# GNN stack on one Trainium2 core: register loads of nine words a tile in place of 24, unpacked by register operations

## The chip, the cores and the metric

The kernel runs on one core of a Trainium2 chip. Its engines are TensorE (PE, with PEld for its weight loads), VectorE (DVE), ScalarE (ACT), GpSimd (POOL) and SyncE (SP). Each has a sequencer that takes the instructions of its own stream in order, hands the big ones to the engine, and carries out register operations, branches and register loads itself; the trace lists those under DVEq, PEldq and so on. The metric is the device time of one execution, in microseconds.

## The reference, cut to what matters

Four graph networks run one after the other on 3,125 nodes with 256 features and 100,000 edges sorted by target; each is added to its input and normalised.

```python
edge_index = jnp.stack([src, dst])
x = _layernorm(x + _L0_gnn_ref(x, edge_index, ...))   # four GCN convolutions
x = _layernorm(x + _L1_gnn_ref(x, edge_index, ...))   # attention, a selective scan, a gate
x = _layernorm(x + _L2_gnn_ref(x, ...))               # three relational layers
x = _layernorm(x + _L3_gnn_ref(x, src, dst, ...))     # attention, 2 heads
```

The first two and the last use the edges only through how many edges lead from node to node. So the kernel first counts them into a dense table of 3,200 x 3,200 (the adjacency), and later stages read that table. The change lies in this counting.

## The kernel before

The stages run one behind the other, with a barrier between them. The counting is done twice near the start. `adjacency` counts by target: 25 tiles of 128 target nodes, each cut into 8 groups of 16 targets (`PER` = 8). `first_target_tile` counts the first target tile by relation: 8 tiles of 8 pairs of targets. Both have the same loops.

The edges lie in 782 chunks of 128. A group needs the chunks `first` to `first + 4 * count`, in `count` batches of 4 chunks; `before` is the number of batches ahead of it, from which ring slots and semaphore values follow. Since the graph is data, the three numbers are found on the chip by `edge_tables`, which writes them as whole numbers into `g.groups`, one row of three words for each of 264 groups (L292 to L294).

At the head of every tile DVE and PE each run `groups_of`: one register load of 24 words (3 for each of 8 groups, L2752), then register operations (`max` with 0 and copies, L2757 and L2758). Then come the tile's 8 groups. For each batch DVE makes two tables of zeros and ones: `mine` (L495, or L357 in the second count), `low` (L498, L360) and `high` (L501, L363); PE multiplies them in four matmuls that add into a PSUM bank (L545, L410). There are two ring slots (`RING` = 2): DVE's wait for a free slot stands ahead of `mine`, PE's wait for `high` ahead of its matmuls. Within a batch DVE's sequencer waits for `mine` ahead of `high`, so that it comes to the next batch while `high` still runs.

At the start of a group PE clears the bank by a matmul with zeros (L540, L405). Between groups PE also turns and sums the tile before (L555, L560, L562), ACT copies the counts out (L602, L610) and SP stores them (L628 to L638). In `adjacency` DVE's stream is one loop body for all tiles; PE's holds two tiles a turn.

A register load on a sequencer stands in line like everything else: what follows in that stream is not issued until the words are there.

Of the kernel before, what the change touches and what calls it, by code (L numbers as in the profile page):

```python
# [4 lines left out]
F32, BF16, F16, I32 = mybir.dt.float32, mybir.dt.bfloat16, mybir.dt.float16, mybir.dt.int32  # L5
ALU, ACT, AX = mybir.AluOpType, mybir.ActivationFunctionType, mybir.AxisListType
# [6 lines left out]
C = -(-E // P)  # L13
# [12 lines left out]
NG = NP // GD  # L26
PER = P // GD
# [6 lines left out]
NOWHERE = 788  # L34
PIECES = 3
NPAIR = P // 2
NONE = 2.0 ** 13


# [97 lines left out]
def edge_tables(nc, g, src, dst, kind):  # L137
# [6 lines left out]
    with Phase(nc, "edge") as ph:  # L144
# [15 lines left out]
        span = ph.sb("span", [H, 3, 2])  # L160
        flat = ph.sb("flat", [1, 2, NG + NPAIR])
        work = ph.sb("work", [1, 5, NG + NPAIR])
        tiles = ph.sb("tiles", [1, 5, T])
        psum = [ph.ps(f"t{k}", [P, 2 * BANK]) for k in range(3)]
        pend = ph.ps("pend", [2 * CT, P])
        dram_ends = nc.dram_tensor("ends_rows", (2, W), F32).ap()
        dram_span = nc.dram_tensor("span_rows", (2, NG + NPAIR), F32).ap()
        s_fill, s_in, s_val, s_end, s_T, s_Tc, s_st, s_row, s_v, s_io, s_sp, s_fl = ph.sems(
# [12 lines left out]
        def _(sp):  # L181
# [14 lines left out]
            with nc.allow_non_contiguous_dma(reason="400 numbers"):  # L196
                for k in range(2):
                    sp.dma_start(dram_span[k, 0:NG].rearrange("(h q) -> q h", q=H), span[:, 0:2, k]).then_inc(s_st, 16)
                    sp.dma_start(dram_span[k, NG:].rearrange("(q o) -> q o", o=1), span[0:NPAIR, 2, k:k + 1]).then_inc(s_st, 16)
            sp.wait_ge(s_st, 80)  # L200
# [20 lines left out]
        def _(dve):  # L221
# [37 lines left out]
            first, count, total, ones, upto = (work[:, k, :] for k in range(5))  # L259
# [29 lines left out]
            v(nc.vector.tensor_scalar(steps_t, steps_t, float(AHEAD + 1), None, ALU.max))  # L289
            for a, b in ((0, NG), (NG, NG + NPAIR)):  # L290
                v(nc.vector.tensor_tensor_scan(total[:, a:b], ones[:, a:b], count[:, a:b], 0.0, ALU.mult, ALU.add))
            nc.vector.tensor_copy(g.groups[:, :, 0], first)  # L292
            nc.vector.tensor_copy(g.groups[:, :, 1], count)
            nc.vector.tensor_tensor(g.groups[:, :, 2], total, count, ALU.subtract)  # L294


def whole(v, nc, x, size):
# [7 lines left out]
def first_target_tile(nc, g, later):  # L305

    W = CT * P
    NB = NPAIR // PER
    with Phase(nc, "own0") as ph:
# [23 lines left out]
        def _(dve):  # L333
# [12 lines left out]
            dve.wait_ge(s_flag, 1)  # L346
            nc.vector.tensor_scalar(g.tile_base[:, 0:1], flag[:, :], NONE, -float(HALF), ALU.mult, ALU.add)
            nc.vector.tensor_copy(few[:, :], flag[:, :]).then_inc(s_few, 1)
            dve.wait_ge(s_num, 1)
            regs = tile_registers(dve, "pair")  # L350
            slot_of = lambda a, slot: a[:, bass.ds(slot, 1)]

# [15 lines left out]
            with dve.Fori(0, NB, 1) as t:  # L368
                for k, (first, count, before) in enumerate(groups_of(nc, dve, g, t + T, regs)):
                    with dve.Fori(0, count, 1) as j:  # L370
                        batch(t * PER + k, first, before, j)
# [77 lines left out]
def adjacency(nc, g):  # L449

    with Phase(nc, "adj") as ph:
# [31 lines left out]
        def _(dve):  # L483
            nc.vector.memset(far[:, :], 2.0 ** 100).then_inc(s_v, 1)
            dve.wait_ge(s_io, 1)
            nc.vector.tensor_copy(num1[:, :, :], numi[:, :, :]).then_inc(s_num, 1)
            dve.wait_ge(s_num, 1)
            regs = tile_registers(dve, "group")
            slot_of = lambda a, slot: a[:, bass.ds(slot, 1)]

# [15 lines left out]
            with dve.Fori(0, T, 1) as t:  # L506
                for k, (first, count, before) in enumerate(groups_of(nc, dve, g, t, regs)):
                    with dve.Fori(0, count, 1) as j:
                        batch(t * PER + k, first, before, j)
# [2232 lines left out]

def tile_registers(eng, name):

    return ([eng.alloc_register(f"{name}{k}") for k in range(3 * PER)],
            [eng.alloc_register(f"{name}_before{k}") for k in range(PER)])


def groups_of(nc, eng, g, t, regs):

    loaded, counted = regs
    eng.reg_load(loaded, g.groups[0:1, bass.ds(t * PER, PER), :].rearrange("o n k -> o (n k)"))  # L2752
    why = "made by edge_tables within these bounds"
    most = -(-C // Q)
    spans = []
    for k in range(PER):
        eng.reg_alu(counted[k], loaded[3 * k + 2], 0, ALU.max)  # L2757
        first, count, before = eng.snap(loaded[3 * k]), eng.snap(loaded[3 * k + 1]), eng.snap(counted[k])  # L2758
        spans.append((nc.s_assert_within(first, 0, C - 1, skip_runtime_bounds_check_because=why),
                      nc.s_assert_within(count, 1, most, skip_runtime_bounds_check_because=why),  # L2760
                      nc.s_assert_within(before, 0, NG * most, skip_runtime_bounds_check_because=why)))
    return spans


# [173 lines left out]
def program(nc, x, src, dst, kind, noise, gcn, local, ssm, mix, rel, last, out):  # L2938
    ctx = ExitStack()
    with ctx:  # L2940
        g = Shared()

        def sb(name, shape, dt=F32):
            return ctx.enter_context(nc.sbuf_tensor(f"g_{name}", shape, dt))

        def dram(name, shape, dt=F32):
            return nc.dram_tensor(name, shape, dt).ap()

        g.ident = sb("ident", [P, P])
        g.ones = sb("ones", [P, P])  # L2950
        g.zeros = sb("zeros", [P, BANK], BF16)
        g.numbers = sb("numbers", [P, NP], F16)
        g.ones16 = sb("ones16", [P, 1], BF16)
        g.group_number = sb("group_number", [P, NG])
        g.key_lo = sb("key_lo", [P, CT * P], F16)
        g.key_hi = sb("key_hi", [P, CT * P], F16)
        g.key_group = sb("key_group", [P, CT * P], F16)
        g.groups = sb("groups", [1, NG + NPAIR, 3], I32)
        g.few = sb("few", [1, 1])
        g.tile_first, g.tile_steps, g.tile_shared = (sb(f"tile_{n}", [1, T]) for n in ("first", "steps", "shared"))  # L2960
        g.tile_base = sb("tile_base", [P, T])
        g.lanes = sb("lanes", [P, P, Q], F16)
        g.low_tiles = sb("low_tiles", [1, 1], I32)
        g.outdeg = sb("outdeg", [P, T])
        g.dsts = sb("dsts", [P, CT * P], F16)
        g.rows = sb("rows", [P, CT * P], I32)
        g.spans = sb("spans", [1, T, 5], I32)
        g.turns = sb("turns", [1, 1], I32)
        g.ident16 = sb("ident16", [P, P], BF16)
        g.strips_before = sb("strips_before", [1, 32], I32)  # L2970
        g.indeg = sb("indeg", [P, T])
        g.dinv = sb("dinv", [P, T])
        g.rank = sb("rank", [P, T], I32)
        g.adj = dram("adj", (NP, NP))
        g.strips = dram("strips", (2 * NP, NP), BF16)
        g.absent = dram("absent", (NP, NP), BF16)
        g.near = dram("near", (NP, REL * P), BF16)
        xs = [dram(f"x{n}", (NP, D)) for n in range(4)]
        raw, silu_z = dram("in_raw", (2, P, NP)), dram("in_silu_z", (2, P, NP))
        hl, ym = dram("h_local", (NP, D)), dram("y_sorted", (NP, D))  # L2980


        g.waited = ctx.enter_context(nc.semaphore("waited"))
        g.pool_sems = [ctx.enter_context(nc.semaphore(f"pool_dma{n}")) for n in range(36)]

        def clear():

            free = nc.free_semaphores
            nc.all_engine_barrier(sems_to_clear=range(min(free), max(free) + 1))

        g.clear = clear

        def stage(f, *args):
            f(nc, g, *args)
            clear()

        def graph(nc, g, later):
            constants(nc, g)
            edge_tables(nc, g, src, dst, kind)
            adjacency(nc, g)  # L3000
            later.counts = later.sb("counts", [P, T, REL * P], BF16)
            first_target_tile(nc, g, later)

        with Phase(nc, "rank") as ph:
            ranking = Ranking(nc, g, ph, noise)
            ph.stored = ph.sem("stored")
            graph(nc, g, ph)
            load_x(nc, g, x, xs[0], ph)
            ranking.keys()
            gcn_stack(nc, g, xs[0], ranking, *gcn, xs[1])  # L3010
            nc.sync.wait_ge(ph.stored, 16)
        clear()
        stage(local_branch, xs[1], *local, hl, ssm[0], raw, silu_z)
        stage(mamba, raw, silu_z, *ssm[1:], ym)
        stage(mixed_branches, xs[1], hl, ym, *mix, xs[2])
        stage(relational_stack, xs[2], *rel, xs[3])
        last_attention(nc, g, xs[3], *last, out)
# [34 lines left out]
```

## Time and profile before

| | us |
|---|---|
| median of three timed runs | 8249.09 (8238.42 to 8252.1) |
| the profiled execution, its time | 8173.91 |
| its span, first to last instruction | 8172.3 |
| `adjacency`, from the first register load to the last tile's end | about 578 |
| `first_target_tile` with what stands around it | about 181 |

The profiled execution was 0.9% below the median of the timed runs. In the views, a bracket behind a row is the time for which the engine sat idle ahead of it and what ended that; "issue" is idle time in which the engine waited for nothing that the profile shows, its own sequencer not having come that far.

### The profile page before, as it was taken

To read this page: it belongs to the slowest core of one execution; us is meant where nothing else is said; L and a number is where in the kernel's file an instruction comes from. 1 tells how busy PE (TensorE), PEld (TensorE's weight loads), DVE (VectorE), ACT (ScalarE), POOL (GpSimd) and SP (SyncE) were. 2 spreads that over 40 slices of the span, in tenths; PEclk is the share of its full clock that TensorE was granted. 3 is DMA by queue.
4 is the path that set the end of the run, shared out by engine and by line. 5 is a ranking of instruction groups with operands and counts; after the bars stand their busy time and mean duration, and the time that the engine had idled before them with its cause. 6 is when DMAs were issued, how large, how long until landed. Compare 5 with 4: busy or idle time off the path is not lost. (4 is left out here: it accounts for less than half of the span.)

```text
span 8172.3 us, 85767 instructions
## 1 busy us (share of the span) xinstructions
PE 4409.9 (54%) x18652; PEld 2330.1 (29%) x18653; DVE 4316.7 (53%) x6172; ACT 1679.3 (21%) x2539; POOL 2045.7 (25%) x2132
## 2 busy tenths in 40 slices
PE   4786565207886255276755566555557344431384
PEld 2353464102222022163422233222234111110121
DVE  7777474889997599325422233222223111126895
ACT  1363111105553322134200011000111000010252
POOL 0000000400000000100265555565444666640000
PEclk8998687659998577698867788677778566665797
DMA  1351664424443356324445445555445444443343
GB/s 38 119 202 52 211 231 141 151 89 135 137 135 111 110 209 251 110 67 161 173 149 156 141 158 166 151 154 157 131 141 159 139 136 137 135 139 116 126 137 108
DMA packets 490550, 1157.96 MB, mean 142 GB/s; under 512 B 63716, under 2 KB 293145, under 8 KB 470326
## 3 DMA queue, kind: packets, MB, share of 16 engines
q1 hardware_dynamic: 327970, 599.79, 22.2%
q0 software_dynamic: 135824, 448.21, 18.7%
q10 hardware_dynamic: 26676, 109.04, 3.6%
q8 instruction: 32, 0.52, 0.0%
q14 instruction: 48, 0.39, 0.0%
HBM read 888.71 MB, written 268.11 MB: 142 GB/s over the span
## 5 line engine op out<-in xcount | busy, mean ns | idle before, releaser
L2440 POOL DMA_INDIRECT rel1s_rows<-rel_table,rel1s_at x644 | 619.8, 962 | 551.5 <-issue 224.5
L2440 POOL DMA_INDIRECT rel0s_rows<-rel_table,rel0s_at x644 | 619.6, 962 | 487.5 <-issue 228.5
L2440 POOL DMA_INDIRECT rel2s_rows<-rel_table,rel2s_at x644 | 618.8, 961 | 368.4 <-issue 284.0
L1574 PE MATMUL gatx_acc<-gatx_w,gatx_feat 128*65 128x400 f32 x1600 | 581.9, 507 | 175.1 <-DVE gatx_w L1487 175.1
L2545 PE MATMUL rel2s_acc<-rel2s_rows,rel2s_hot 128*128 x732 | 345.2, 492 | 413.0 <-issue 394.9
L1841 POOL DMA_INDIRECT mixa_y<-y_sorted,g_rank x25 | 23.8, 952 | 1742.3 <-PEq L79 1734.9
L2545 PE MATMUL rel1s_acc<-rel1s_rows,rel1s_hot 128*128 x732 | 302.4, 444 | 254.2 <-issue 220.5
L1527 ACT ACTIVATE gatx_w<-gatx_w,gatx_s 128x800 f32<-128x800 f32 x400 | 362.8, 954 | 352.0 <-DVE gatx_w L1479 349.4
L2545 PE MATMUL rel0s_acc<-rel0s_rows,rel0s_hot 128*128 x732 | 298.9, 440 | 248.8 <-issue 204.9
L1479 DVE SCALAR_TENSOR_TENSOR gatx_w<-gatx_t,gatx_s 128x800 f32 (+1 forms) x400 | 407.9, 1078 | 1.2 <-ACT gatx_t L1521 1.2
L1487 DVE SCALAR_TENSOR_TENSOR gatx_w<-gatx_w,gatx_adj 128x1600 f32<-128x1600 f32 x200 | 370.0, 1852 | 0.0
L2027 PE MATMUL mamb_acc<-mamb_st,g_ident 128*128 128x512 f32 (+1 forms) x448 | 254.5, 734 | 209.0 <-DVE mamb_st L2018 209.0
L1355 DVE CUSTOM_DVE_ANT_0 gatm_junk<-gatm_srow,gatm_gone 128x3200 bf16<-128x3200 f32 x100 | 343.2, 3487 | 43.0 <-DMA gatm_gone<-absent 38.7
L1574 PEld LDWEIGHTS gatx_acc<-gatx_w,gatx_feat 128*65 128x65 f32 x1600 | 205.8, 138 | 548.0 <-DVE gatx_w L1487 306.0
L1574 PE MATMUL latx_acc<-latx_w,latx_feat 128*65 128x400 f32 x800 | 291.0, 507 | 111.0 <-DVE latx_w L1487 110.9
L545 PE MATMUL adj_acc<-adj_high,adj_low 128*128 x1196 | 289.4, 369 | 97.0 <-DVE adj_high L501 90.4
L2548 PE MATMUL rel2s_acc<-rel2s_rows,rel2s_hot 128*128 x732 | 243.9, 333 | 101.4 <-issue 98.4
L501 DVE TENSOR_TENSOR adj_high<-adj_num,adj_mine 128x1600 f16 x299 | 294.4, 985 | 0.0
L2548 PE MATMUL rel1s_acc<-rel1s_rows,rel1s_hot 128*128 x732 | 225.5, 308 | 55.2 <-issue 53.6
L2548 PE MATMUL rel0s_acc<-rel0s_rows,rel0s_hot 128*128 x732 | 223.1, 305 | 52.2 <-issue 50.2
L2545 PEld LDWEIGHTS rel2s_acc<-rel2s_rows,rel2s_hot 128*128 x732 | 88.9, 121 | 557.8 <-issue 535.1
L842 PE MATMUL agg_acc<-agg_split,agg_strip 128*128 128x192 bf16 (+1 forms) x2500 | 234.8, 252 | 0.1
(593 smaller groups left out, 8711.0 us busy)
## 6 DMA issues: line engine op xcount, KB each, us to landing
mamb_bc<-dbc SPq DMA_DIRECT2D x64, 1600.0 KB, 6.7
agg_strip<-strips SPq DMA_DIRECT2D x100, 800.0 KB, 5.9
gatx_adj<-adj SPq DMA_DIRECT2D x200, 400.0 KB, 3.0
adj<-adj_counts SPq DMA_DIRECT2D x25, 1600.0 KB, 7.1
latx_adj<-adj SPq DMA_DIRECT2D x100, 400.0 KB, 3.0
rel_table<-rel0p_prod POOLq DMA_DIRECT2D x25, 1536.0 KB, 5.4
rel_table<-rel0s_prod ACTq DMA_DIRECT2D x25, 1536.0 KB
rel_table<-rel1s_prod ACTq DMA_DIRECT2D x25, 1536.0 KB
```

The source lines that it names most:

```text
L501: nc.vector.tensor_tensor(slot_of(high, slot).rearrange("p a k n q -> p (a k) n q"), num1[:, :, :].unsqueeze(1).to_broadcast([P, Q // 2, W ...
L545: last = nc.tensor.matmul(bank[:, 0:W16], low[:, bass.ds(slot, 1), :, i].rearrange("p a n -> p (a n)"), high[:, bass.ds(slot, 1), i // 2, ...
L842: last = nc.tensor.matmul(acc[u][:, 0:W], strip[u][:, s * P:(s + 1) * P], split[:, s, :], start=False, stop=False)
L1355: last = nc.vector.tensor_tensor_reduce(out=junk[:, h, :], in0=srow[:, h, :], in1=gone[u][:, :], scale=1.0, scalar=-3e38, op0=ALU.subtract ...
L1479: last = nc.vector.scalar_tensor_tensor(w[u][:, h, :], t1[:, at, bass.ds(c, WIDE)], s08[:, bass.ds(s, 1), at], t2[:, at, bass.ds(c, WIDE)] ...
L1487: nc.vector.scalar_tensor_tensor(w[u][:, :, :], w[u][:, :, :], 1.0, adj[u][:, :].unsqueeze(1).to_broadcast([P, 2, WIDE]), ALU.min, ALU.mul ...
L1527: last = nc.scalar.activation(w[u][:, h, :], w[u][:, h, :], ACT.Exp, bias=s02[:, bass.ds(s, 1), heads(k) + h])
L1574: last = nc.tensor.matmul(acc[k][h][b][:, :], feat[u][:, h * 65:(h + 1) * 65], w[u][:, h, b * J:(b + 1) * J], start=False, stop=False)
L2027: last = nc.tensor.matmul(acc[:, a:b], ident[:, :], st[s % 2][:, a:b], start=False, stop=s == S - 1)
L2440: pool.indirect_dma_start(rows[:, u, k, :], None, table, bass.IndirectOffsetOnAxis(ap=at[:, n:n + 1], axis=0)).then_inc(s_in[u], 16)
L2545: ins = nc.tensor.matmul(bank[:, :], to, row[:, 0:2 * D], start=start and k == 0, stop=False)
L2548: last = nc.tensor.matmul(bank[:, D:2 * D], to, row[:, 2 * D:3 * D], start=False, stop=False)
```

## The change

`g.groups` now has one row for each of the 33 tiles, of nine words: for each of the 8 groups `count * 1024 + first` in one word, and the `before` of the first group. `edge_tables` packs them in one operation and writes the `before` by another, in place of three. `groups_of` loads nine words and works the numbers out by register operations: `first` by a mask, `count` by a shift, each group's `before` as a running sum.

```diff
@@ -34,6 +34,7 @@
 NOWHERE = 788
 PIECES = 3
 NPAIR = P // 2
+FIRSTS = 1024
 NONE = 2.0 ** 13
 
 
@@ -289,9 +290,9 @@
             v(nc.vector.tensor_scalar(steps_t, steps_t, float(AHEAD + 1), None, ALU.max))
             for a, b in ((0, NG), (NG, NG + NPAIR)):
                 v(nc.vector.tensor_tensor_scan(total[:, a:b], ones[:, a:b], count[:, a:b], 0.0, ALU.mult, ALU.add))
-            nc.vector.tensor_copy(g.groups[:, :, 0], first)
-            nc.vector.tensor_copy(g.groups[:, :, 1], count)
-            nc.vector.tensor_tensor(g.groups[:, :, 2], total, count, ALU.subtract)
+            by_tile = lambda a: a.rearrange("o (t q) -> o t q", q=PER)
+            nc.vector.scalar_tensor_tensor(g.groups[:, :, 0:PER], by_tile(count), FIRSTS, by_tile(first), ALU.mult, ALU.add)
+            nc.vector.tensor_tensor(g.groups[:, :, PER], by_tile(total)[:, :, 0], by_tile(count)[:, :, 0], ALU.subtract)
 
 
 def whole(v, nc, x, size):
@@ -2742,23 +2743,30 @@
 
 def tile_registers(eng, name):
 
-    return ([eng.alloc_register(f"{name}{k}") for k in range(3 * PER)],
+    return ([eng.alloc_register(f"{name}{k}") for k in range(PER + 1)],
+            [eng.alloc_register(f"{name}_first{k}") for k in range(PER)],
+            [eng.alloc_register(f"{name}_count{k}") for k in range(PER)],
             [eng.alloc_register(f"{name}_before{k}") for k in range(PER)])
 
 
 def groups_of(nc, eng, g, t, regs):
 
-    loaded, counted = regs
-    eng.reg_load(loaded, g.groups[0:1, bass.ds(t * PER, PER), :].rearrange("o n k -> o (n k)"))
+    loaded, first, count, before = regs
+    eng.reg_load(loaded, g.groups[0:1, bass.ds(t, 1), :].rearrange("o n k -> o (n k)"))
+    eng.reg_alu(before[0], loaded[PER], 0, ALU.max)
+    for k in range(PER):
+        eng.reg_alu(first[k], loaded[k], FIRSTS - 1, ALU.bitwise_and)
+        eng.reg_alu(loaded[k], loaded[k], 10, ALU.logical_shift_right)
+        eng.reg_alu(count[k], loaded[k], 1, ALU.max)
+        if k:
+            eng.reg_alu(before[k], before[k - 1], count[k - 1], ALU.add)
     why = "made by edge_tables within these bounds"
     most = -(-C // Q)
     spans = []
     for k in range(PER):
-        eng.reg_alu(counted[k], loaded[3 * k + 2], 0, ALU.max)
-        first, count, before = eng.snap(loaded[3 * k]), eng.snap(loaded[3 * k + 1]), eng.snap(counted[k])
-        spans.append((nc.s_assert_within(first, 0, C - 1, skip_runtime_bounds_check_because=why),
-                      nc.s_assert_within(count, 1, most, skip_runtime_bounds_check_because=why),
-                      nc.s_assert_within(before, 0, NG * most, skip_runtime_bounds_check_because=why)))
+        spans.append((nc.s_assert_within(eng.snap(first[k]), 0, C - 1, skip_runtime_bounds_check_because=why),
+                      nc.s_assert_within(eng.snap(count[k]), 1, most, skip_runtime_bounds_check_because=why),
+                      nc.s_assert_within(eng.snap(before[k]), 0, NG * most, skip_runtime_bounds_check_because=why)))
     return spans
 
 
@@ -2955,7 +2963,7 @@
         g.key_lo = sb("key_lo", [P, CT * P], F16)
         g.key_hi = sb("key_hi", [P, CT * P], F16)
         g.key_group = sb("key_group", [P, CT * P], F16)
-        g.groups = sb("groups", [1, NG + NPAIR, 3], I32)
+        g.groups = sb("groups", [1, (NG + NPAIR) // PER, PER + 1], I32)
         g.few = sb("few", [1, 1])
         g.tile_first, g.tile_steps, g.tile_shared = (sb(f"tile_{n}", [1, T]) for n in ("first", "steps", "shared"))
         g.tile_base = sb("tile_base", [P, T])
```

For one tile and engine the code states, before, 8 `max` and 24 copies (`snap`); the build packs them, on DVE, into four packed rows (named ISA in the order, FUSED_REGOPS in the trace). After, it states 8 masks, 8 shifts, 9 `max`, 7 additions and 24 copies, 56 in all; on DVE nine of them stand alone (REGISTER_ALU) and 47 are packed into ten rows with 2, 3, 3, 3, 3, 3, 3, 8, 10 and 9 results.

DVE at the head of a tile of `adjacency`, before: ISA is a packed row of register operations, the last four rows belong to the first batch.

```order
L506 ISA
L2752 TENSOR_LOAD g_groups
L2757 ISA x4
L508 UNCONDITIONAL_BRANCH
L508 ISA
L495 ISA x2
L495 SCALAR_TENSOR_TENSOR adj_mine<-g_key_group,g_group_number,g_key_hi 128x4
```

The same place now; where rows are left out, the pair of L2758 and L2759 stands seven more times.

```order
L507 ISA
L2755 TENSOR_LOAD g_groups
L2756 REGISTER_ALU
L2758 REGISTER_ALU
L2759 ISA
...
L2769 ISA
L2767 ISA
L509 UNCONDITIONAL_BRANCH
L509 ISA
L496 ISA x2
L496 SCALAR_TENSOR_TENSOR adj_mine<-g_key_group,g_group_number,g_key_hi 128x4
```

Between the load and the first `mine` there stood seven rows without the branch's own; now there are 22, fifteen of them more than before.

PE at the head of a tile in its loop, before.

```order
L478 ISA
L2752 REGISTER_ALU
L2752 TENSOR_LOAD g_groups
L2757 REGISTER_ALU
L2758 ISA x8
L540 MATMUL adj_acc<-g_zeros 128x400
```

The same place now.

```order
L479 ISA
L2755 TENSOR_LOAD g_groups
L2756 REGISTER_ALU
L2759 ISA x8
L2768 ISA x8
L541 MATMUL adj_acc<-g_zeros 128x400
```

On PE eight packed rows are added between the load and the first matmul; the `REGISTER_ALU` ahead of the load is gone.

DVE in a batch of the second and each later group, before.

```order
L508 ISA
L495 ISA x2
L495 SCALAR_TENSOR_TENSOR adj_mine<-g_key_group,g_group_number,g_key_hi 128x4
L498 ISA
L498 TENSOR_TENSOR adj_low<-g_lanes,g_key_lo 128x512
```

The same place now.

```order
L509 ISA
L496 ISA x2
L496 REGISTER_ALU
L496 SCALAR_TENSOR_TENSOR adj_mine<-g_key_group,g_group_number,g_key_hi 128x4
L499 ISA
L499 TENSOR_TENSOR adj_low<-g_lanes,g_key_lo 128x512
```

One register operation more stands in each such batch, ahead of `mine`: the build now spreads the addresses of this step over one more row.

## Rows read from the trace of the kernel before

**Rows 1.** Stretches (us): length, busy us and instructions by engine, PEclk, DMA share, GB/s.

```profile
72.00:650.00 578.00, 421.05 (x2988) 244.71 (x2988) 447.17 (x897) 249.37 (x319) 0.00 (x0) 0.91 0.40 136
650.00:831.00 181.00, 106.90 (x500) 54.49 (x498) 128.04 (x274) 44.87 (x70) 2.12 (x1) 0.83 0.05 18
```

**Rows 2.** Groups by line, 60 to 660 us, DVE: count, busy us, mean ns, idle before.

```profile
L495 DVE SCALAR_TENSOR_TENSOR adj_mine<-g_key_group,g_group_number,g_key_hi x299 | 66.1, 221 | 129.2 <-issue 85.4 <-PE adj_acc L545 37.6
...
L294 DVE TENSOR_TENSOR g_groups<-edge_work 1x264 int32<-1x264 f32 x1 | 0.5, 483 | 0.0
```

**Rows 3.** Timeline of the second tile's head: start us, us, then DVE's rows.

```profile
145.37 0.98 DVE L501 TENSOR_TENSOR adj_high<-adj_num,adj_mine 128x1600 f16 x1
148.92 0.22 DVE L495 SCALAR_TENSOR_TENSOR adj_mine<-g_key_group,g_group_number,g_key_hi  x1 [2.57 <-issue]
```

**Rows 4.** The same head in PE's timeline.

```profile
150.53 0.51 PE L540 MATMUL adj_acc<-g_zeros 128*128 128x400 bf16 x1 [2.95 <-issue]
151.01 0.49 PE L545 MATMUL adj_acc<-adj_high,adj_low 128*128 x1
```

**Rows 5.** Line 2752 in three stretches: ns min/median/max, first and last start us.

```profile
L2752 DVEq TENSOR_LOAD <-g_groups x10: 1599/1604/1882, 72.1 to 383.5; - x10
...
L2752 DVEq TENSOR_LOAD <-g_groups x15: 1981/2074/2177, 402.7 to 631.2; - x15
...
L2752 DVEq TENSOR_LOAD <-g_groups x8: 1599/1602/1605, 673.2 to 809.0; - x8
```

**Rows 6.** Register operations by line: DVE at one head, PE at one head, DVE 402-650.

```profile
L2757 DVEq FUSED_REGOPS  x4: 201/204/214, 147.4 to 148.1; - x4
...
L2758 PEldq FUSED_REGOPS  x8: 41/41/47, 456.2 to 456.9; - x8
...
L508 DVEq ALU_OP  x121: 40/40/40, 402.1 to 647.1; - x121
...
L508 DVEq FUSED_REGOPS  x120: 58/58/65, 405.8 to 645.7; - x120
```

**Rows 7.** Other register loads: one word, then five (L2933), rows 0 to 4.

```profile
L967 DVEq TENSOR_LOAD <-g_low_tiles x1: 325/325/325, 829.5 to 829.5; - x1
...
L2933 DVEq TENSOR_LOAD <-g_spans x1: 601/601/601, 5160.0 to 5160.0; - x1
L2933 DVEq TENSOR_LOAD <-g_spans x1: 1202/1202/1202, 5167.9 to 5167.9; - x1
L2933 DVEq TENSOR_LOAD <-g_spans x1: 1195/1195/1195, 5254.1 to 5254.1; - x1
L2933 DVEq TENSOR_LOAD <-g_spans x1: 1195/1195/1195, 5346.8 to 5346.8; - x1
L2933 DVEq TENSOR_LOAD <-g_spans x1: 601/601/601, 5419.6 to 5419.6; - x1
```

**Rows 8.** Stretches around a DVE load of the middle part, columns as in rows 1.

```profile
452.10:453.20 1.10, 1.10 (x8) 0.65 (x7) 0.56 (x1) 0.00 (x0) 0.00 (x0) 1.00 0.83 332
453.20:454.20 1.00, 1.00 (x9) 0.64 (x7) 0.00 (x0) 0.39 (x1) 0.00 (x0) 1.00 0.00 0
```

**Rows 9.** DVE's waits, 60 to 831 us: us in total, times, longest us.

```profile
DVE adj_mine L495 <- issue: 85.4, 75, 3.8
DVE adj_mine L495 <- PE adj_acc L545: 37.6, 40, 1.9
DVE own_mine L357 <- issue: 25.0, 24, 3.3
...
DVE own_mine L357 <- PE own_acc L410: 11.6, 13, 1.3
```

**Rows 10.** One stretch at the lower clock, and PE's timeline before and in it.

```profile
459.30:462.70 3.40, 3.40 (x20) 2.07 (x19) 2.60 (x5) 1.61 (x2) 0.00 (x0) 0.50 1.01 321
...
457.50 0.88 PE L545 MATMUL adj_acc<-adj_high,adj_low 128*128 x4 [0.21 <-issue]
...
461.26 1.54 PE L545 MATMUL adj_acc<-adj_high,adj_low 128*128 x4
```

## The prediction

> **What bounds the kernel now.** I read the stretches first, then the groups by line, then the timeline across one tile's head, then the sequencers' own rows. The two counts take 578 and about 181 us of the span [rows 1]; nothing else uses `groups_of`, and the stages stand behind barriers, so what a tile gains or loses here moves the end of the kernel by as much. In the first count DVE is busy for 447 of 578 us [rows 1]. Its idle time is nearly all in front of `mine`: 129.2 us, of which 85.4 us end by "issue" and 37.6 us by PE's matmuls [rows 2].
>
> The timeline shows where the issue time is. The last `high` of a tile starts at 145.37 and lasts 0.98 us; the next tile's first `mine` starts at 148.92, after 2.57 us of idle engine [rows 3]. PE stands still at the same head for 2.95 us and starts its first counting matmul at 151.01 [rows 4]. So neither engine covers the other's head: both load the same row, and PE then needs DVE's first `high`, which ended at about 150.5 (148.92 and the 1.6 us of a batch). A tile's head is on the path on both engines, 33 times.
>
> Inside the head the load takes 1.60 us in the first ten tiles and in the second count, and 2.07 us in fifteen tiles between [rows 5]. There the copy of the table of absent edges to memory runs at the same time: in the head at 452 us the DMA engines are 0.83 busy during the first half of the load and idle during the second [rows 8]. Behind the load come four packed rows of 204 ns whose starts lie 0.23 us apart (147.4 to 148.1) [rows 6], 0.94 us together; then the first batch's own address operations.
>
> **The change part by part.** Three things change at each head, one in each batch, one once.
>
> *The load.* It fetches 9 words in place of 24. One word took 0.325 us on DVE [rows 7], 24 took 1.60. By these two alone a word costs (1.60 - 0.325) / 23 = 0.055 us and 9 words 0.77. But the loads of five words say that the count does not decide alone. Rows 0 to 4 of that table took 0.60, 1.20, 1.20, 1.20 and 0.60 us [rows 7]: one row in four takes half the time of the others. A row there is 20 bytes long, so every fourth starts on a multiple of 16 bytes and the three between do not; a row of 24 words is 96 bytes, a multiple of 16 in every tile. I read this as: a load that starts on such a place takes four words at a time, any other takes its words singly. Then 24 words are six steps of 1.60 / 6 = 0.27 us, five aligned words are a step of four and one word (0.60), and five words that are not aligned cost 1.20 / 5 = 0.24 us each. The new row of nine words is 36 bytes: again only every fourth starts on a multiple of 16. In 24 of 33 tiles the load should take between 1.20 + 4 x (1.20 - 0.325) / 4 = 2.07 and 9 x 0.24 = 2.16 us, I take 2.1, which is 0.5 more than now; in nine (tiles 0, 4, ... 32) 0.60 and another step of 0.27, which is 0.87, or 0.73 less. The slowing by the copy to memory, 0.47 us, I leave as it is; its end is early in the load.
>
> *The register operations on DVE.* Nine stand alone at 40 ns [rows 6] and the same 0.03 us between rows that the packed rows show (0.235 - 0.204): 0.64 us. Ten packed rows hold 47 results. A row of three results takes 58 to 65 ns, 0.02 us a result; the rows of eight take 0.025 a result [rows 6]. Seven small rows with 20 results by the first price are 0.40, three large ones with 27 by the second 0.69, ten gaps 0.31. Sum 2.04 in place of 0.94: 1.10 us more. With the low price throughout it is 0.96, with the high one 1.22. Nothing covers it: the operations need the words and the first batch needs the results.
>
> *The register operations on PE.* Eight packed rows of 41 ns start 0.10 us apart (456.2 to 456.9) [rows 6]; eight more make 0.8 us. The load changes as on DVE, by +0.5 or -0.73.
>
> *The head.* DVE's becomes longer by 0.5 + 1.10 = 1.6 us in 24 tiles and by 0.37 in nine; PE's by 1.3 and 0.07. In the fifteen tiles of the middle PE waits for DVE's first `high`, and DVE decides. In the others PE comes up to 1.1 us later than that `high`, since the longest of DVE's waits for PE is 1.9 us and their mean 37.6 / 40 = 0.94 [rows 9]; there the smaller number counts in part, and I take 1.4. The sum: 11 tiles of the middle at 1.6 are 17.6, 13 others at 1.4 are 18.2, nine aligned at 0.3 are 2.7: 38.5 us more.
>
> *The batch.* In groups 2 to 8 one more operation stands ahead of `mine`, 0.07 us of sequencer time. While DVE is still at `high` it is hidden. Where `mine` waits for its slot, it comes behind the wait and is paid. The waits are 75 + 40 + 24 + 13 = 152 [rows 9]; without the 33 heads 119 remain, which makes 8.4 us at most; I take 8, and 0 as the other end.
>
> *The clock.* Behind a head PE's granted clock stands at the lower level (0.50, 1.2 GHz) for a stretch of 3.40 us in the example, and a batch that took 0.88 us takes 1.54 [rows 10]. A head in which PE rests longer can make such stretches longer. A second stretch costs two batches of 0.66 more, less what DVE hides: about 1 us in a tile. I take 4 us in all, with 0 and 15 as bounds.
>
> *The table.* `edge_tables` writes in two operations what took three; the one of 264 elements takes 0.48 us [rows 2]. About 0.5 us less, once.
>
> Together 38.5 + 8 + 4 - 0.5 = 50 us. On the profiled execution's 8173.9 that is 8224; on the median of the timed runs, 8249.1, it is 8299. Span and time differ there by under 2 us, so the sum can be moved from one to the other. With the low price of operations (-4.6 us), no cost in the batches and none by the clock it is +34; with the high price (+4), 15 us by the clock and a slower load under the copy to memory in eleven tiles (0.25 each) it is +68.
>
> **The rivals.**
>
> *The load costs by the word, wherever it starts.* This is the case that ends on the other side of slower. Place: the load at each of the 66 heads. Price: 0.77 us, as above, so 0.83 less than now. DVE's head then grows by 1.10 - 0.83 = 0.27, PE's shrinks by 0.03. About 0.15 a tile is left, 5 us, and the batches' 8 us: +12 us, 8261, no change that can be told. It decides from a load under about 1.0 us in every tile, where DVE's head grows by less than 0.5. For it speaks that one word and 24 words fit a line; against it that five words took 0.60 and 1.20 with nothing changed but the row.
>
> *The load costs much more by the word.* Priced by the dearest word in the rows, 0.24 us, 15 words fewer are 3.6 us, each head loses 2.5, 33 heads 82, and the batches' 8 us leave 8175. It needs a load that falls by over 1.6 us a tile, which is all that it takes now: 24 such words would be 5.8 us and were 1.60 [rows 5, 7]. 3 in 100. The Trainium skill, "Runtime: NRT & Kernel Launch", section "Instruction fetch mechanics", states such a price, about 200 ns for each register, in bulk too; by it the kernel would take about 8194. The trace does not agree: its 24 words took 67 ns each.
>
> *The wait for a slot swallows the longer head.* DVE waits for PE ahead of its third batch in many tiles, 37.6 + 11.6 us in all [rows 9]. If PE's head did not grow, DVE's growth would vanish there. It does grow, by eight packed rows and the same load, so this takes back at most what I took by using 1.4. If it took back all 49 us, +0 to +10 us would be left.
>
> *The clock goes down for good.* If after the longer rest each head is followed by two stretches at 1.2 GHz, 33 tiles lose about 1 us more and the sum is 50 - 4 + 33 = 79: 8328. For it speaks that a stretch at the lower clock already follows the head as it is [rows 10]; against it that PE's rest of 2.95 us [rows 4] grows by 1.3 only, less than a half.
>
> **How the numbers follow.** The forecast, +34 to +68, gets 72 in 100. The load by the word gets 13 and lands within the bound; the dear word gets 3 and ends faster; the swallowing wait gets 4, the clock 8. The bound of a measurement is about 0.2%, 16.5 us here. Slower by more than that: 72 + 8 and a little of the others, 81 in 100; within: 15; faster: 4. The likeliest is 8299. The range reaches down to take in the load by the word, 8255, and up to 8325, short of the clock's full price.
>
> **What would show it.** In the changed kernel's trace the load's row should show two kinds, about 2.1 and about 0.87 us, in the order one short, three long; a single duration near 0.8 makes the rival right, and a single one near 2.1 makes my reading of the start wrong. Nine single operations of 40 ns and ten packed rows should span about 2.0 us behind it on DVE, and PE's packed rows 1.6 us. DVE's idle time ahead of the first `mine` should be about 4.2 us where it was 2.57, and about 2.9 in every fourth tile. The number of waits within tiles should stay and their mean grow by under 0.1 us. The busy times of `low`, `high` and the matmuls should not move, and neither should any stage behind 831 us; if one does, places in memory have changed something that I have not counted.

## The result

The changed kernel took 8296.9 us (median of ten runs, 8275.3 to 8346.7), the kernel before on the same chip 8233.0 (8197.8 to 8272.7). The ratio of the means is 1.0092, with a 95% interval of 1.0063 to 1.0121: about 76 us more, 52 to 100. (The two medians lie 64 us apart.) The profiled run of the changed kernel spans 8287.3 us.

The two counts are longer and do the same work, as the stretches say (columns as in [rows 1]; the third row is all that stands behind the counts):

```profile
71.00:718.00 647.00, 433.17 (x2988) 247.90 (x2988) 447.62 (x898) 250.09 (x321) 0.00 (x0) 0.86 0.37 122
718.00:911.00 193.00, 105.64 (x498) 54.16 (x498) 128.54 (x274) 44.33 (x69) 2.12 (x1) 0.81 0.05 17
911.00:8288.00 7377.00, 3882.94 (x15143) 2030.53 (x15143) 3701.56 (x4922) 1382.96 (x2148) 2034.42 (x2112) 0.75 0.46 146
```

DVE is busy for 447.6 us in the first count where it was busy for 447.2 [rows 1]. Its added time is idle time ahead of `mine`, as the group by line (first count) and DVE's waits (both counts) show:

```profile
L496 DVE SCALAR_TENSOR_TENSOR adj_mine<-g_key_group,g_group_number,g_key_hi x299 | 66.2, 221 | 197.0 <-issue 135.2 <-PE adj_acc L546 58.3
```

```profile
DVE adj_mine L496 <- issue: 135.2, 96, 5.2
DVE adj_mine L496 <- PE adj_acc L546: 58.3, 49, 3.3
DVE own_mine L358 <- issue: 40.1, 21, 5.4
...
DVE own_mine L358 <- PE own_acc L411: 8.3, 9, 1.0
```

The idle time was 129.2 us and is 197.0 [rows 2]. Both parts grew: issue from 85.4 to 135.2, and the wait for PE from 37.6 to 58.3 [rows 9], which the prediction took to grow hardly. At the second tile's head, DVE's timeline [rows 3] and PE's [rows 4] now read:

```profile
149.19 0.98 DVE L502 TENSOR_TENSOR adj_high<-adj_num,adj_mine 128x1600 f16 x1
155.03 0.22 DVE L496 SCALAR_TENSOR_TENSOR adj_mine<-g_key_group,g_group_number,g_key_hi  x1 [4.85 <-issue]
```

```profile
157.84 0.51 PE L541 MATMUL adj_acc<-g_zeros 128*128 128x400 bf16 x1 [6.48 <-issue]
158.33 0.49 PE L546 MATMUL adj_acc<-adj_high,adj_low 128*128 x1
```

DVE rests for 4.85 us where it rested for 2.57, PE for 6.48 where it rested for 2.95. PE's head, already a little the longer one, is more so now: its first counting matmul comes at 158.33, 1.7 us behind the end of DVE's first `high` (156.6), where it came 0.5 behind (151.01 and 150.5). The loads, by part of the counts as in [rows 5], and PE's beside them; the last row is PE's in tiles 1 to 9 of the kernel before:

```profile
L2755 DVEq TENSOR_LOAD <-g_groups x10: 852/2074/2099, 71.4 to 413.5; - x10
L2755 PEldq TENSOR_LOAD <-g_groups x9: 849/4102/4900, 151.5 to 415.5; - x9
...
L2755 DVEq TENSOR_LOAD <-g_groups x15: 1108/2341/2474, 435.8 to 697.8; - x15
...
L2755 PEldq TENSOR_LOAD <-g_groups x8: 854/2167/2171, 732.3 to 890.7; - x8
L2755 DVEq TENSOR_LOAD <-g_groups x8: 861/2075/2081, 740.4 to 888.8; - x8
```

```profile
L2752 PEldq TENSOR_LOAD <-g_groups x9: 1616/1777/2327, 147.8 to 385.9; - x9
```

In the second count the eight DVE loads are 2077, 2081, 2075, 861, 2075, 2079, 2073 and 861 ns: every fourth is short. And in tiles 1 to 9 PE's loads that start off 16 bytes take 3.5 to 4.9 us, while the aligned ones (those that start on a multiple of 16 bytes) of tiles 4 and 8 take 0.86 and 0.85.

Behind the load stand, at one head (816 to 821 us), DVE's packed rows with shift, maximum and sum (line 2759) and PE's:

```profile
L2759 DVEq FUSED_REGOPS  x8: 96/134/234, 817.6 to 819.3; - x8
L2759 PEldq FUSED_REGOPS  x8: 68/107/121, 819.5 to 820.7; - x8
```

From the end of the load to the first `mine` DVE takes 3.23 us where it took 1.58; from PE's load to its first matmul it is 2.27 where it was 0.97.

### The profile page after: what moved, and what is told of

Same layout as the page of the kernel before. It is cut to its first block and busy times, and to the rows that moved or that the text cites. A ratio compares the mean times of both kernels' runs of the same rounds, so it can differ in the third digit from the quotient of the medians.

```text
span 8287.3 us, 86765 instructions
## 1 busy us (share of the span) xinstructions
PE 4426.3 (53%) x18652; PEld 2336.6 (28%) x18653; DVE 4317.0 (52%) x6171; ACT 1679.6 (20%) x2539; POOL 2046.3 (25%) x2132
```

## Where the time went, in one table

For each profile the idle time ahead of all 376 `mine` is split by the place in the tile: first batch (33 heads), third batch (the first that needs a slot from PE), all others. "Load" is DVE's in the second count, where no transfer runs; "way" is load end to first `mine`; "end" is the first instruction behind the counts. All us.

| kernel | load | way | heads | third | other | end |
|---|---|---|---|---|---|---|
| before | 1.60 | 1.58 | 95.0 | 25.3 | 46.7 | 829.6 |
| before, second profile | 1.60 | 1.58 | 95.0 | 25.6 | 48.6 | 833.1 |
| changed | 2.08 / 0.86 | 3.23 | 154.8 | 41.9 | 50.7 | 910.2 |
| rows of 12 words | 0.85 | 3.23 | 125.5 | 26.6 | 50.4 | 866.5 |
| 24 words, rows of 25 | 5.37 / 1.61 | 1.59 | 258.5 | 36.2 | 51.9 | 1009.3 |
| operations alone | 1.62 | 3.23 | 150.3 | 29.1 | 50.4 | 894.2 |
| other shift | 0.85 | 3.45 | 132.2 | 28.6 | 56.8 | 881.6 |
| by kind | 0.85 | 2.78 | 109.2 | 28.9 | 54.3 | 859.3 |
| no packing | 1.35 | 1.84 | 99.5 | 23.6 | 60.2 | 846.7 |

The change adds 59.8 us in the heads, 16.6 ahead of third batches and 4.0 elsewhere: 80.4 of the 80.6 us by which the counts end later. Of the 16.6 us, 9.8 come in tiles 1 to 9 (10.4 to 20.2) and 7.8 in tiles 10 to 24 (5.6 to 13.4), and the second count has 1.1 less. The span grew by 115.0; the other 34 us lie behind the counts, where DVE's busy time is the same to about 0.1 us: 3701.56 above, and in the kernel before

```profile
831.00:8173.00 7342.00, 3876.64 (x15143) 2026.34 (x15143) 3701.68 (x4922) 1382.92 (x2148) 2033.83 (x2112) 0.75 0.46 146
```

The unchanged kernel, profiled again, spans 8217.0 in place of 8172.3, with 3.5 us of that in the counts. So stages that nobody touched differ by about 40 us between two profiles of one kernel, and a difference in time is read from the counts' own table and from many timed runs, not from two spans.

## The experiments

**Rows of 12 words**: the changed kernel, aligned.

```
-    eng.reg_load(loaded, g.groups[0:1, bass.ds(t, 1), :]...
+    eng.reg_load(loaded, g.groups[0:1, bass.ds(t, 1), 0:PER + 1]...
...
-        g.groups = sb("groups", [1, (NG + NPAIR) // PER, PER + 1], I32)
+        g.groups = sb("groups", [1, (NG + NPAIR) // PER, PER + 4], I32)
```

> The changed kernel with a row of the table made 12 words long (9 are loaded as in the changed kernel), so that every row begins on a multiple of 16 bytes. Nothing else differs. Theory (a load is dear where its row begins off a multiple of 16 bytes): VectorE's loads in the counting stage of the own pairs take 0.86 us in all eight tiles, where three of four took 2.08; TensorE's likewise, and its loads of 3.5 to 4.9 us in tiles 1 to 9 fall too, as the aligned ones among them (0.85) were not slowed; the counts end about 24 x 1.2 = 29 us earlier from VectorE's heads and some 14 us earlier from the third batches that waited for TensorE, at about 867 us of the span in place of 910 (829.6 in the kernel before): the time stays about 0.4% above the kernel before. Rival (a load is paid by the word, wherever its row begins, and the two kinds come from what else runs at the time): 2.08 and 0.86 stay, and 910 stays.

```profile
L2755 PEldq TENSOR_LOAD <-g_groups x11: 847/854/1050, 69.6 to 417.6; - x11
...
L2755 DVEq TENSOR_LOAD <-g_groups x8: 849/852/856, 705.5 to 845.2; - x8
```

All loads are short, PE's of tiles 0 to 10 too (first row). The counts end at 866.5, 43.7 earlier: 29.3 in the heads and 15.3 ahead of third batches, as expected. Timed: 1.0028 of the kernel before (0.9997 to 1.006). So the place where a row begins causes both. Of the 15.3 us, 12.4 are in tiles 1 to 9, where PE's loads were long. Rows of 48 bytes begin on a multiple of 32 only every second time, and all are short: a multiple of 16 is enough.

**24 words in rows of 25**: the kernel before, put off 16 bytes.

```
-    eng.reg_load(loaded, g.groups[0:1, bass.ds(t * PER, PER), :]...
+    eng.reg_load(loaded, g.groups[0:1, bass.ds(t, 1), 0:3 * PER]...
...
-        g.groups = sb("groups", [1, NG + NPAIR, 3], I32)
+        g.groups = sb("groups", [1, (NG + NPAIR) // PER, 3 * PER + 1], I32)
```

> The kernel before, its three words a group and its register operations as they were, with 8 groups in a row of 25 words in place of 24: three rows of four begin off a multiple of 16 bytes. Theory (alignment): 24 words at 0.23 us = 5.5 us in three tiles of four and 1.60 in every fourth on VectorE where no copy to memory runs, so 24 x 3.9 = 94 us more, plus what TensorE's loads of 5.5 us and more add in tiles 1 to 9: the counts end at 925 to 960 us in place of 829.6. Rival (by the word): 1.60 everywhere, and the counts end at 830.

DVE's loads in tiles 1 to 10, then in the second count:

```profile
L2754 DVEq TENSOR_LOAD <-g_groups x10: 1602/9602/9909, 151.6 to 468.1; - x10
...
L2754 DVEq TENSOR_LOAD <-g_groups x8: 1605/5364/5376, 828.1 to 988.6; - x8
```

The quiet loads came as expected, 5.37 us. Where they ran into transfers, in every tile off 16 bytes of the first count and on both engines, they took 8.9 to 10.1, and the end was 1009, past the range given. The rival by the word is out. 5.37 / 24 is 224 ns a word; the aligned 24 words took 67 each. The Trainium skill, "Runtime: NRT & Kernel Launch", section "Instruction fetch mechanics", puts a register at about 200 ns, in bulk too: the words off 16 bytes come near it with 224 ns here, the aligned ones with 67 do not agree.

**Operations alone**: the changed kernel with `3 * PER` words loaded, from rows of `3 * PER`.

> The changed kernel's packing and its register operations, with 24 words loaded from rows of 24 (aligned; the last 15 are zeros and not used): what differs from the kernel before is the register operations alone. Theory (the operations are the larger part of the loss): VectorE's load 1.60 us as before, load end to first compare 3.23 us in place of 1.58; the gaps ahead of the first compare of a tile grow by 1.65 us x 33 = 54 us, and the counts end at about 885 us, against 829.6 before and 910 in the changed kernel. Rival (the loads that begin off 16 bytes are the larger part, the operations hide behind the last batch of the tile before): the counts end under 850.

The heads grew by 55.3 (54 expected), the way was 3.23, the end 894.2, 9 later than expected; third batches and others added 7.5. So, one step after another: the operations cost 894.2 - 829.6 = 64.6 us, nine aligned words in place of 24 give back 27.7 (866.5 - 894.2), and rows off 16 bytes take 43.7.

**Other shift**: rows of 12 words, and

```
-        eng.reg_alu(loaded[k], loaded[k], 10, ALU.logical_shift_right)
+        eng.reg_alu(loaded[k], loaded[k], 10, ALU.arith_shift_right)
```

> The kernel with rows of 12 words, the logical shift to the right replaced by the arithmetic one (on a signed word; the words are positive, so the counts are the same). Theory A (a shift is dear in a packed row of register operations): the packed rows with shift, maximum and sum stay at 134 ns, and load end to first compare at 3.23 us. Theory B (dear is the change from the unsigned to the signed type within the row): the rows fall to 60 to 70 ns and the way to the first compare by 7 x 70 = 0.5 us; the counts end some 16 us earlier than with rows of 12 words alone.

```profile
L2759 DVEq ALU_OP  x8: 45/45/45, 808.9 to 810.8; - x8
...
L2760 DVEq FUSED_REGOPS  x7: 85/85/223, 809.2 to 810.9; - x7
```

Neither theory held. This shift isn't packed at all: it stands alone at 45 ns, and the row left with maximum and sum takes 85. The way grew to 3.45. A shift costs 49 ns in the row (134 - 85) and 45 alone, and maximum and sum 85 together, not the 0.02 us a result of [rows 6].

**By kind**: rows of 12 words, and all masks first, then all shifts, maxima and sums.

```
+    for k in range(PER):
+        eng.reg_alu(first[k], loaded[k], FIRSTS - 1, ALU.bitwise_and)
+    for k in range(PER):
+        eng.reg_alu(loaded[k], loaded[k], 10, ALU.logical_shift_right)
...
```

> The kernel with rows of 12 words, its register operations written kind by kind: eight masks, eight shifts, eight maxima, seven sums, in place of group by group. The same 33 results. After the run with the other shift neither of its two theories stands as worded: without the shift a packed row of maximum and sum still takes 85 to 92 ns, with it 134. Theory C (a result that needs the one just ahead of it in its row costs some 45 ns, one that doesn't some 20): the rows of six shifts or six shifts and maxima take about 135 ns, and load end to first compare falls from 3.23 to about 2.7 us. Theory D (every result worked out in a packed row costs about 43 ns, only copies cost 20): those rows take 250 to 260 ns, and the way is about 3.0 us, shorter only by the gaps between fewer rows.

The first row below holds six shifts (292 ns) and the next two shifts with four maxima (168); then four maxima with three sums, and four sums with six copies:

```profile
L2760 DVEq FUSED_REGOPS  x2: 168/230/292, 788.7 to 789.0; - x2
...
L2762 DVEq FUSED_REGOPS  x1: 201/201/201, 789.2 to 789.2; - x1
...
L2764 DVEq FUSED_REGOPS  x1: 226/226/226, 789.4 to 789.4; - x1
```

The way fell by 0.44 us to 2.78, with the same 33 results, near what C said. But C's reason is wrong: six shifts that don't need each other took 49 ns each. D's is wrong too: four maxima beside two shifts took 168 - 2 x 49 = 70, some 18 each. What is left is a table, not a rule: a shift 45 to 49 ns wherever it stands, other results 18 to 30 in rows of six to ten and some 20 in the batch's row of three [rows 6], but 43 in the row of maximum and sum. Why that row is dear is not settled.

**No packing**: 8 first chunks, 8 counts and one batch number, no masks, no shifts.

```
-        eng.reg_alu(first[k], loaded[k], FIRSTS - 1, ALU.bitwise_and)
-        eng.reg_alu(loaded[k], loaded[k], 10, ALU.logical_shift_right)
-        eng.reg_alu(count[k], loaded[k], 1, ALU.max)
+        eng.reg_alu(count[k], loaded[PER + k], 1, ALU.max)
...
```

> The changed kernel without packing: a row of the table holds 8 first chunks, 8 counts and one batch number (17 words, loaded from rows of 20, so aligned), and the batch numbers are still summed up in registers; masks and shifts are gone. Load: four times four words at 0.267 us and one at 0.32, so 1.39 us on VectorE in every tile. Theory (the masks and shifts are most of the loss by operations): load end to first compare 1.9 to 2.1 us, so load and operations together 3.3 to 3.5 us against 3.19 in the kernel before, 4.08 with rows of 12 words and 5.30 in three tiles of four of the changed kernel; the counts end at 830 to 845 us. Rival (sums that wait for each other are the loss): the way stays over 2.6 us, and the counts end over 855.

One DVE load of the second count:

```profile
L2755 DVEq TENSOR_LOAD <-g_groups x1: 1347/1347/1347, 775.1 to 775.1; - x1
```

Load 1.35 and way 1.84 make 3.19, as in the kernel before and a little under the forecast; the sums cost little in long rows, which the rival said they would not. The end, 846.7, is just past the range: 13.5 us more ahead of other batches, whose cause is not shown. So masks and shifts, with the short rows in which they leave the maxima and sums, are 3.23 - 1.84 = 1.39 of the 1.65 us by which the way grew; written by kind they cost 0.44 less.

**A copy beside the own pairs**: the changed kernel, with a transfer where none ran.

```
+        @block.sync
+        def _(sp):
+            for i in range(36):
+                for n in range(6):
+                    a = (i % 2 * 6 + n) * P
+                    sp.dma_start(spare[a:a + P, :], g.lanes[:, :, :]...).then_inc(s_spare[i % 2], 16)
...
```

> The changed kernel with a transfer added beside the counting stage of the own pairs, where none runs: SyncE copies a constant tile of 128 x 1024 bytes to a spare place in memory, twelve copies on the way at a time, through most of the stage. Results are as before. Theory (a load whose row begins off 16 bytes is dear beside a transfer, one that begins on it hardly): while the copies run, loads of the tiles off 16 bytes rise from 2.08 and 2.17 us to 3 to 5 us on both engines (4.1 to 4.9 were measured on TensorE beside a DMA share of 0.64 to 0.74), and those of every fourth tile from 0.86 to no more than 1.2. Rival (the long loads of TensorE in tiles 1 to 9 come from the adjacency stage itself: from its other instructions on TensorE, or from the queues of the loop): the loads stay at 2.1 and 0.86.

Two stretches of the second count, with the copies and after them, and the loads with the copies (three tiles off 16 bytes, one on it):

```profile
740.00:830.00 90.00, 48.93 (x198) 23.06 (x199) 57.82 (x120) 14.24 (x24) 0.00 (x0) 0.75 0.80 265
840.00:917.00 77.00, 44.83 (x203) 22.81 (x202) 52.27 (x120) 20.17 (x34) 0.00 (x0) 0.84 0.00 0
```

```profile
L2767 DVEq TENSOR_LOAD <-g_groups x3: 3327/3437/3542, 740.3 to 803.0; - x3
L2767 PEldq TENSOR_LOAD <-g_groups x2: 3899/3917/3935, 783.2 to 805.1; - x2
...
L2767 DVEq TENSOR_LOAD <-g_groups x1: 1219/1219/1219, 823.1 to 823.1; - x1
L2767 PEldq TENSOR_LOAD <-g_groups x1: 1261/1261/1261, 825.1 to 825.1; - x1
```

At a DMA share of 0.80 a load off 16 bytes takes 1.2 to 1.8 us more, an aligned one 0.4. When the copies end, 2.08 and 0.86 are back. So the transfers lengthen the loads, not the stage. An aligned load is slowed too, to 1.22 and 1.26 us, which the expectation of the first run had wrong. Why PE's aligned loads escape in the first count, the stretches around its loads of tiles 1 (from 151.5) and 4 (from 262.2) in the changed kernel show:

```profile
151.50:153.00 1.50, 0.00 (x0) 0.00 (x0) 0.00 (x0) 1.47 (x2) 0.00 (x0) 1.00 0.00 1
153.00:155.60 2.60, 0.00 (x0) 0.00 (x0) 0.57 (x2) 1.81 (x1) 0.00 (x0) 0.66 1.03 287
262.20:263.10 0.90, 0.06 (x2) 0.00 (x0) 0.00 (x0) 0.75 (x2) 0.00 (x0) 1.00 0.00 0
263.10:266.00 2.90, 0.34 (x1) 0.10 (x1) 1.26 (x3) 2.60 (x1) 0.00 (x0) 1.00 0.71 197
```

In tiles 1 to 9 the store of the tile just counted begins 1.4 to 1.8 us behind the start of PE's load. A load of 0.86 us is over by then. One that would take 2.17 alone still has words to fetch, singly, runs into the store and takes 3.5 to 4.9.

**Loads by group**: the kernel before, with each group's words loaded just ahead of it, three, then four from a row of four.

```
+    for k in range(PER):
+        eng.reg_load(loaded, g.groups[0:1, bass.ds(t * PER + k, 1), 0:3]...
...
```

> The kernel before with its load cut up: each group's three words stand in a row of four and are loaded, raised and copied just ahead of that group, on both engines, in place of all 24 ahead of the tile. A load of three words is put at 0.27 to 0.33 us by the four-word step of the aligned loads; with the address (a row of four results, 0.1) and the row of four results behind it (0.09) a group costs VectorE's sequencer 0.55 to 0.65 us, of which some 0.34 hides behind the high comparison of the batch ahead. Theory (what a load costs is what doesn't hide behind the batch ahead, so cutting it up hides a part): the gap ahead of a tile's first compare falls from 2.55 to about 0.5 us, seven others grow by 0.2 to 0.3 each; the counts end 0 to 25 us earlier, at 805 to 830. Rival (the sequencer has no room left between batches): seven gaps grow by 0.5 or more, and the counts end at 850 or later.

> As the run that loads by group, but each group's load takes all four words of its row (the fourth is a zero and not used) in place of three. The load of three words took 0.75 us, three times 0.25, though its row began on 16 bytes. Theory (words go four at a time only where all four are wanted, else one at a time): 0.27 to 0.33 us a load, 0.45 less for each of 264 groups on each engine, and the counts end at 870 to 920 us where the run with three words ended at 1013. Rival (a load of its own has a floor near 0.75): 0.75 and more stays, and so do 1000 us and more.

DVE's loads in the second count, of three words and of four:

```profile
L2754 DVEq TENSOR_LOAD <-g_groups x61: 743/747/760, 852.9 to 1006.0; - x61
```

```profile
L2755 DVEq TENSOR_LOAD <-g_groups x64: 339/344/357, 716.4 to 861.3; - x64
```

The first expectation missed by over 180 us: three aligned words took 0.25 us each, near the 0.23 of words off 16 bytes, and the counts ended at 1013. Four took 0.344 together, and the end was 867.8. Words go four at a time only where all four are asked for. Cutting the load up did not pay either way.

**Load ahead**: the kernel before, the next tile's words in six pieces of four behind groups 2 to 7.

```
+def load_ahead(eng, g, t, regs, k):
+    if 1 <= k <= 6:
+        load_piece(eng, g, t + 1, regs, k - 1)
...
```

> The kernel before, with the 24 words of the next tile loaded in six pieces of four aligned words behind the groups 2 to 7 of the tile at hand (the registers are free once their contents are copied at the head), on both engines; a spare row of zeros is put behind the table's last. Theory (a load costs what doesn't hide behind the batch ahead): the head loses its load of 1.6 us, its gap falls from 2.55 to about 0.9; a piece costs the sequencer 0.4 to 0.45 us with its address row, of which 0.34 hides, so six gaps grow by about 0.1: 0.9 to 1.0 us a tile, 30 us in all; the counts end at 790 to 815 us (829.6 in the first profile of the kernel before), and the time is 0.2 to 0.5% under the kernel before. Rival (TensorE, which comes two batches later to its own head, sets the pace once VectorE's head is short, or a piece costs over 0.7 us beside the transfers of the adjacency stage): the counts end at 830 or later, and the time is as before.

Pieces beside transfers, in the quiet second count, and DVE's waits:

```profile
L2765 DVEq TENSOR_LOAD <-g_groups x150: 340/553/1019, 111.9 to 672.8; - x150
...
L2765 DVEq TENSOR_LOAD <-g_groups x48: 340/344/356, 718.3 to 842.9; - x48
```

```profile
DVE adj_mine L502 <- issue: 78.4, 141, 4.3
DVE adj_mine L502 <- PE adj_acc L555: 72.9, 52, 3.8
```

In the second count it works: the head's gap falls from about 2.55 to about 1.0, and from first to last `mine` it takes 139.3 us where it took 148.0. In the first count a piece takes up to 1.02 us beside the transfers, the wait for PE nearly doubles, from 37.6 to 72.9, and first to last `mine` takes 597 us where it took 571. The counts end at 849.3, and the time is 1.0015 of the kernel before (0.9993 to 1.0037): the rival's side.

**The kernel before again.**

> The kernel before, unchanged, for a second profile. It tells how much of a difference between two profiles is no more than the spread: theory (the first tile of 45 batches and the batches within tiles depend on the clock that TensorE is granted, the heads do not): the loads take 1.60 us again and load end to first compare 1.58, the sum of the heads is within 2 us of 95.0, and the counts end within 15 us of 829.6.

All three held: 1.60 and 1.58, 95.0, and 833.1.

## Why the prediction was right, and where it was not

The time was forecast at 8299 and came at 8297; slower by over 0.2% was given 81 in 100. That the two meet within 2 us is luck. The growth was forecast at 50 us, 34 to 68; the medians differ by 64, but the means by 76 (with 50 just below the interval) and the ends of the counts by 80. The median of the kernel before over ten runs is 16 us below that of the three among them that the sum was added to, and that made up for the missing 14 between the medians. Of the missing 30 between the counts, the heads hold 21 (59.8 in place of 38.5) and the third batches 17, for which the sum had no term; batch and clock took about 8 less than their 12. By steps:

- *The load*: right. 2.08 and 0.86 us against 2.1 and 0.87, one short and three long, and both runs that move only the row's start confirm the reading. The rival by the word, the likeliest of the others, is out.
- *The register operations on DVE*: the step that failed. Seven small rows "by the first price" were put at 0.40 us together; they take 0.90, one 96 ns and the others 134 or a little more, the shift 45 to 49 of it. The price came from batch rows that hold no shift and no maximum. Operations and rows span 2.54 us at the head shown where about 2.0 were forecast. The way grew by 1.65 us in place of 1.10, and 0.55 x 33 is 18 us of the missing 30. Hence gaps of 4.79 and 3.72 us in the second count where 4.2 and 2.9 were forecast.
- *The head*: where PE comes later than DVE, 0.2 us of the growth was taken off in 13 tiles and 0.07 in nine. Nothing came off: in the second count the gap grew from 2.55 to 4.79, 0.1 more than the load's 0.48 and the way's 1.65 make together. That is another 3 us.
- *The register operations on PE*: +1.30 us where 0.8 was forecast, for the same reason: 107 ns a row, not the 41 of [rows 6].
- *"The slowing by the copy to memory, 0.47 us, I leave as it is"*: wrong. On DVE the middle part's loads came out at 2.34, where 2.1 and 0.47 would be 2.57. But PE's longer loads of tiles 1 to 9 ran into a store that the shorter ones met late or not at all, and took 3.5 to 4.9 us. DVE meets that at its third batch: 9.8 of the 16.6 us that the sum did not hold. The 7.8 us in tiles 10 to 24 are only in part PE's loads (up to 2.9 us there): with rows of 12 words these tiles still have 4.8 of them, and what makes those is not shown.
- *The batch*: 8 forecast, 4.0 seen at "other", clock and all; two profiles of the kernel before differ by 1.9 there. So most of the added operation seems to be hidden.
- *The clock*: PE's granted clock fell from 0.91 to 0.86 in the first count, and PE was busy for 12 us more there [rows 1]. How much of that reached DVE can't be split from the rest; "other" leaves it 4 us at most, and it may have a part in the third batches. The clock rival, another 29 us, is not seen.
- *The wait for a slot*: the rival said that it would take back the growth. In the second count it took back 1.1 us. In the first it did the reverse, in tiles 1 to 9 since PE's head grew more than DVE's there.

## What to carry to other kernels

Price a register load by the place where each row begins and by whether whole groups of four words are asked for, not by the word: padding a row of 9 words to 12 gave back 44 of 80 us, and three words cost more than four. Price unpacking by the rows of register operations that the program really contains, on both engines, with the price of that very operation; here saving 15 words of load (0.75 us) bought 1.65 us of operations. And before a duration is carried over, look at which transfer starts just behind it on each engine: a step that grows may run into it.

## What was not expected

Loads of registers are slowed by transfers that have nothing to do with them: 24 words off 16 bytes rose from 5.4 us to as much as 10.1, nine from 2.1 to as much as 4.9, an aligned load of nine from 0.86 to as much as 1.26. Three words of an aligned row took 0.75 us and four took 0.34. A logical shift is packed with its neighbours and an arithmetic one is not, at nearly the same price, 49 and 45 ns.
